# One more group's message layer moved from the first to the second edge phase, and a start that is issued in another order

## The chip, the cores and the metric

The kernel runs on one core of a Trainium2 chip. The metric is the device time of one execution in microseconds (us). PE is the matrix engine (TensorE), DVE VectorE, ACT ScalarE, POOL GpSimd, and SP the SyncE engine, which here only issues transfers.

## What is computed

A message-passing layer over 25000 nodes with 256 features and 12500 edges, followed by a layer norm:

```python
feat  = concatenate([x[dst], x[src], edge_attr], axis=1)      # 12500 x 768
h     = silu(feat @ w_full1.T + b_full1) @ w_full2.T + b_full2
score = sigmoid(bn(h, gamma_int, beta_int))                   # bn over all edges
m     = silu(feat @ w_n1.T + b_n1) @ w_n2.T + b_n2
out   = segment_sum(score * m, dst, 25000)
x     = layernorm(x + relu(x + bn(out, gamma_bn, beta_bn)))   # bn over all nodes
```

The score of every edge needs the statistics of `h` over all edges, so the work falls into a first edge phase (which makes `h`), a second (score, message, sum by receiver), and a pass over the nodes.

## The kernel before, in words

The edges are cut into 24 groups of 512 (`G = 24`) and a tail of 212; two groups, an even and an odd one, make one of `NP = 12` pairs. Every product is done as three matmuls on a high and a low part of each operand (`x_hi`, `x_lo`, `w1h_hi`, ...). A group's 768 features are six chunks of 128 (`KC = 6`). A layer 1 is 36 matmuls of 512 columns: 6 chunks, 2 halves of the output, 3 products. A layer 2 is 12, 2.75 us in the profile.

**Start.** SP loads the edge indices (`idx_raw`) and then the weights (`w1_raw`, `w2_raw`). DVE and PE turn the indices; POOL copies a group's indices into `cur` and gathers node rows with indirect DMAs (`gather`, L428). Sixteen weight units are transposed by PE (L893), rounded by ACT (L481, the high part) and subtracted by DVE (L655, the low part). Between its first two gathers POOL reorders the weights of the edge features (`w1_edge`, L439).

**First edge phase** (`body` in `edges_pe`, one call per pair position `p`). PE does: layer 1 of `h` for the even group, layer 2 of `h` for the odd group before it, layer 1 of the message for the even group (`w1m`), layer 2 of `h` for the even group, layer 1 of `h` for the odd group. Between the chunks of one layer 1 it transposes the gathered rows of the next group (L906; chunks 0 to 3 are node features, 4 and 5 edge features that DVE transposes at L719). ACT rounds each turned chunk (L493), DVE makes its low part (L668). The message layer 1 of the odd groups is not done here: ACT copies their turned features to `x32` (L497) and SP writes them to HBM (`x_turned`, L356). SP also writes the zeros of the result table, two pieces of 1 MB a pair (L312). Results of a pair stay in one of `U = 7` places of `units`; five pairs go to HBM and come back in the second phase (L404).

**Second edge phase** (`body2`). For each group PE does layer 2 of the message, the message's transposes (L1021) and `combine` (L1037), which sums messages of equal receivers within a group. The first half of a pair's two groups also carries three chunks of the message layer 1 of the next pair's odd group, the second half the other three (`l1_b`); their features are read back by SP (L369). ACT copies the sums out (`take_sums`, L601), and POOL adds them to the table in HBM with four indirect DMAs a group (L467). POOL starts a group's adds only when those of the group before have landed (`added`), since two groups may share a receiver. `take_sums(g)` waits until the adds of group g-2 have landed, since `sums` has two places.

**Node pass.** The table is read, transposed and squared for the statistics, and then every row of `x` is normalised and written. It waits for the last add.

Each engine runs its own list in program order; semaphores tie them together.

Of the kernel before, what the change touches and what calls it, by code (L numbers as in the profile page):

```python
# [11 lines left out]
P = 128  # L12
# [18 lines left out]
def gnn_program(nc, x, src, dst, edge_attr, w_full1, b_full1, w_full2, b_full2,  # L31
# [31 lines left out]
    x_dram = nc.dram_tensor("x_turned", (NP, 2, P, HALF * GE), F32, kind="Internal").ap()  # L63
# [25 lines left out]
    with ctx:  # L89
# [108 lines left out]

        def pair_at(p):

            return p + U if p < OUT else (p - OUT + 1) % U

        def home(r):

            return (r + OUT - 1) % U
# [34 lines left out]

        c_ident, c_ones, c_mask = sem("c_ident"), sem("c_ones"), sem("c_mask")
        c_zero, c_idx = sem("c_zero"), sem("c_idx")
        idx_in, w1_in, w2_in, vec_in = sem("idx_in"), sem("w1_in"), sem("w2_in"), sem("vec_in")
        idx_float, idx_turned, idx_ready = sem("idx_float"), sem("idx_turned"), sem("idx_ready")
        w_ordered, w_turned, w_hi, w_lo = sem("w_ordered"), sem("w_turned"), sem("w_hi"), sem("w_lo")
        cur_ready, lane_made = sem("cur_ready"), sem("lane_made")
# [5 lines left out]
        spilled = [sem("spilled0"), sem("spilled1")]  # L252
        x_used, l1h_front, l1h_last = sem("x_used"), sem("l1h_front"), sem("l1h_last")
# [14 lines left out]
        TURN, L2 = 4, 6  # L268
        FRONT, BACK = 0, 2
# [13 lines left out]
        def edges_sp(sp, early):  # L283
            sp.wait_ge(c_idx, 1)
            last = (NT - 1) * P
            for i, v in enumerate((dst, src)):
                sp.dma_start(idx_raw[0:NT - 1, i, :], v[0:last].rearrange("(t p) -> t p", p=P)).then_inc(idx_in, 16)
                sp.dma_start(idx_raw[NT - 1:NT, i, 0:E - last],
                             v[last:E].rearrange("(o p) -> o p", o=1)).then_inc(idx_in, 16)

# [24 lines left out]
            for b in range(2):  # L315
                sp.dma_start(w1_raw[:, b, :, :], w1[b].rearrange("(c m) k -> m c k", m=P)).then_inc(w1_in, 16)
# [3 lines left out]
            sp.wait_ge(w1_in, 32)  # L320
# [11 lines left out]

            sp.wait_ge(turned, KC)
# [3 lines left out]
            for p in range(NP):  # L337
                zeros(2 * p)
                zeros(2 * p + 1)
# [11 lines left out]
                if p < NP - 1:  # L351
# [6 lines left out]

                    sp.wait_ge(e_turned, e_turned_to(at(p, 1), KC - 1))
# [8 lines left out]
            def features(r, half):  # L368
                sp.dma_start(x32[:, half * HALF:(half + 1) * HALF, :].rearrange("p k e -> p (k e)"),  # L369
                             x_dram[r, half]).then_inc(x32_in[half], 16)  # L370
# [15 lines left out]
            for g in range(G + 1):  # L386

                sp.wait_ge(sums_ready, g + 1)
                if g > 0:
                    sp.wait_ge(added, 64 * g)  # L390
# [1144 lines left out]
```

## Time and profile before

| | us |
|---|---|
| median of 3 runs | 972.86 (971.29 to 976.55) |
| the profiled execution | 970.78 |
| its span, first to last instruction | 969.0 |
| PE busy | 884.8 (91%) |
| DVE, ACT, POOL busy | 649.3, 568.3, 411.5 |
| first edge phase, PE's first full-width layer 1 to its last | 33.8 to 444 |
| adds to the table, first issue to last landing | 462.5 to 728 |
| node pass | 728 to 969 |

The profiled execution took 1.8 us more than its span; differences in the span are taken over to the time one for one. A busy PE means that its matmuls, which overlap, leave no hole; it is not a measure of speed.

### The profile page before, as it was taken

Reading aid. Unit: us, or ns where it says so; the run is one execution under the profiler, and the core shown is the slowest. Engines: PE = TensorE matmul, PEld = TensorE weight load, DVE = VectorE, ACT = ScalarE, POOL = GpSimd, SP = SyncE. Lnnn points to the kernel's source line nnn. Section 1 sums busy time; section 2 is a strip of 40 time slices with the busy share of each in tenths; the row PEclk is TensorE's granted clock in tenths of the full one; section 3 lists DMA queues with packets and bytes.
Section 4 is the critical chain, followed back from the end, with each engine's and each line's share of the span. In section 5 each row is a group of like instructions: output and inputs, shape, how many; then the busy total and the mean of one; then the engine's idle time right before and its main releaser. Section 6 shows DMA issues by size and latency. Waiting matters only on the chain.

```text
span 969.0 us, 15112 instructions
## 1 busy us (share of the span) xinstructions
PE 884.8 (91%) x4878; PEld 737.7 (76%) x4878; DVE 649.3 (67%) x1704; ACT 568.3 (59%) x1273; POOL 411.5 (42%) x438
## 2 busy tenths in 40 slices
PE   4999999999999999999999999999606889899993
PEld 3888888888888888887888888888606668787772
DVE  3455565665657566568777777767405997888996
ACT  3344445435443543535767766567215995998997
POOL 5754363445436345300566666666560001223222
PEclk9999999999999999999999999999857999999997
DMA  7998898899669669832587888776459984998995
GB/s 167 249 274 233 253 290 261 246 251 305 158 191 293 191 181 245 244 103 77 127 196 179 208 207 190 180 187 112 58 76 348 421 324 157 363 348 308 347 336 236
DMA packets 166054, 220.91 MB, mean 228 GB/s; under 512 B 63717, under 2 KB 128499, under 8 KB 165995
## 3 DMA queue, kind: packets, MB, share of 16 engines
q1 hardware_dynamic: 137128, 157.54, 51.5%
q0 software_dynamic: 23488, 38.42, 20.3%
q10 hardware_dynamic: 5378, 24.29, 6.1%
q8 instruction: 21, 0.34, 0.1%
q14 instruction: 39, 0.31, 0.1%
HBM read 130.43 MB, written 89.78 MB: 227 GB/s over the span
## 4 chain that ended last, share of the span: by engine, by line
PE 57%; DMA 20%; POOL 13%; issue 5%; DVE 2%; ACT 2%; SPq 0%; POOLq 0%; ACTq 0%; DVEq 0%
PE bank L924 32%; POOL node_table L467 12%; DMA node_table<-sums,cur 10%; PE bank L932 8%; PE bank L1283 7%; DMA rest<-node_table 5%; PE bank L906 4%; DMA rest<-in_x 3%; PE bank L1294 2%; PE bank L1256 1%; PE bank L1290 1%; POOL land L428 1%; DMA xr<-in_x 1%; DMA g<-in_src 1%; DMA out_rows<-xr 1%
## 5 line engine op out<-in xcount | busy, mean ns | idle before, releaser
L428 POOL DMA_INDIRECT land<-in_x,cur x196 | 191.2, 976 | 58.9 <-issue 52.1
L467 POOL DMA_INDIRECT node_table<-sums,cur x98 | 160.5, 1637 | 118.8 <-DMA node_table<-sums,cur 60.4
L668 DVE TENSOR_TENSOR x_lo<-bank,x_hi 128x512 fp32r<-128x512 f32 (+1 forms) x102 | 68.1, 669 | 92.4 <-ACT x L497 49.6
L924 PE MATMUL bank<-x_hi,w1h_hi 128*128 128x512 f32 (+1 forms) x300 | 122.1, 407 | 0.7 <-DVE x_lo L668 0.7
L924 PE MATMUL bank<-x_hi,w1m_hi 128*128 128x512 f32 (+1 forms) x300 | 122.4, 408 | 0.0
L493 ACT ACTIVATE x_hi<-bank 128x512 fp32r<-128x512 f32 (+1 forms) x102 | 59.3, 583 | 104.9 <-PE bank L906 104.9
L924 PE MATMUL bank<-x_lo,w1h_hi 128*128 128x512 f32 (+1 forms) x300 | 117.6, 392 | 0.0
L924 PE MATMUL bank<-x_hi,w1h_lo 128*128 128x512 f32 (+1 forms) x300 | 117.4, 391 | 0.0
L924 PE MATMUL bank<-x_hi,w1m_lo 128*128 128x512 f32 (+1 forms) x300 | 116.5, 388 | 0.0
L924 PE MATMUL bank<-x_lo,w1m_hi 128*128 128x512 f32 (+1 forms) x300 | 115.8, 386 | 0.0
L1283 PE MATMUL bank<-work,rest 128*128 128x128 f32 x680 | 86.4, 283 | 7.3 <-DMA rest<-in_x 4.1
L1283 PEld LDWEIGHTS bank<-work,rest 128*128 128x128 f32 x680 | 79.9, 195 | 16.1 <-issue 8.0
L514 ACT ACTIVATE g<-bank,b1c 128x512 f32<-128x512 f32 (+1 forms) x50 | 30.9, 670 | 89.1 <-PE bank L924 89.1
L601 ACT ACTIVATE sums<-bank 128x1024 f32<-128x1024 f32 (+2 forms) x26 | 25.2, 974 | 85.0 <-PE bank L1037 52.1
L1310 POOL TENSOR_SCALAR rest<-rest,row_rstd,row_shift 128x256 f32<-128x256 f32 x63 | 34.5, 557 | 87.5 <-DVE row_shift L1428 87.5
L1037 PE MATMUL bank<-msg_hi,same 128*128 128x256 f32 x243 | 61.6, 291 | 9.6 <-DVE msg_lo L797 8.9
L924 PEld LDWEIGHTS bank<-x_hi,w1h_lo 128*128 128x128 f32 x300 | 56.9, 190 | 13.3
L924 PEld LDWEIGHTS bank<-x_hi,w1h_hi 128*128 128x128 f32 x300 | 57.0, 190 | 12.2 <-DVE x_lo L668 1.1
L1389 DVE SCALAR_TENSOR_TENSOR rest<-bank,rest 128x256 f32<-128x256 f32 x160 | 66.1, 416 | 0.0
L423 POOL COPY cur<-idx 128x8 int32<-128x8 int32 (+1 forms) x25 | 4.7, 188 | 144.2 <-PE bank L906 136.2
L924 PEld LDWEIGHTS bank<-x_hi,w1m_lo 128*128 128x128 f32 x300 | 56.3, 188 | 12.2
L924 PEld LDWEIGHTS bank<-x_lo,w1h_hi 128*128 128x128 f32 x300 | 57.1, 190 | 11.0
(196 smaller groups left out, 2144.8 us busy)
## 6 DMA issues: line engine op xcount, KB each, us to landing
node_table<-zero SPq DMA_DIRECT2D x25, 1024.0 KB, 11.1
rest<-node_table SPq DMA_DIRECT2D x34, 640.0 KB, 11.2
rest<-in_x SPq DMA_DIRECT2D x32, 640.0 KB, 6.9
out_rows<-rest ACTq DMA_DIRECT2D x30, 640.0 KB
x_turned<-x SPq DMA_DIRECT2D x22, 768.0 KB, 4.4
x<-x_turned SPq DMA_DIRECT2D x22, 768.0 KB, 4.3
land<-in_edge_attr SPq DMA_DIRECT2D x96, 128.0 KB, 6.2
drow<-in_dst SPq DMA_DIRECT2D x48, 256.0 KB, 5.8
```

What stands on the lines that cost most here:

```text
L428: pool.indirect_dma_start(out=land[0:r, slot, kind, t, :], out_offset=None, in_=x, in_offset=bass.IndirectOffsetOnAxis(ap=cur[0:r, slot, k ...
L467: pool.indirect_dma_start(out=table, out_offset=bass.IndirectOffsetOnAxis(ap=cur2[0:r, g % 2, t:t + 1], axis=0), in_=sums[0:r, g % 2, t, : ...
L493: act.activation(x_hl[0][:, k, 0:n], bank[:, TURN + k % 2, 0:n], ACT.Copy).then_inc(hi_ready, 1)
L514: act.activation(g32[:, c, 0:n], bank[:, first + c, 0:n], ACT.Silu, bias=b1c[:, H, c:c + 1]).then_inc(silu_h, 1)
L668: dve.tensor_tensor(x_hl[1][:, k, 0:n], bank[:, TURN + k % 2, 0:n], x_hl[0][:, k, 0:n].bitcast(F32), ALU.subtract).then_inc(lo_ready, 1)
L906: last = pe.transpose(bank[:, TURN + k % 2, t * P:t * P + r], land[0:r, slot, kind, t, half * P:(half + 1) * P], ident[0:r, 0:r])
L924: last = pe.matmul(bank[:, first + c, 0:n], w[wi][:, k, c * P:(c + 1) * P], x_hl[vi][:, k, 0:n], start=(k == 0 and j == 0), stop=(k == KC ...
L932: last = pe.matmul(bank[:, L2 + c, 0:n], w[wi][:, k, c * P:(c + 1) * P], v[vi][:, k, 0:n], start=(i == 0), stop=(i == 3 * MC - 1))
L1037: last = pe.matmul(edge_banks(FRONT)[0:ra, a, :], same[0:rows[b], odd, same_at[b] + a * P:same_at[b] + a * P + ra], msg_hl[v][0:rows[b], b ...
L1283: pe.matmul(z[0:n, i * P:(i + 1) * P], turned_t[:, i * n:(i + 1) * n], diag[:, h * P:(h + 1) * P], start=(not whole and i * P % 512 == 0), ...
L1310: last = pool.tensor_scalar(y, y, one(row_rstd, q, j), one(row_shift, q, j), ALU.mult, ALU.add)
L1389: dve.scalar_tensor_tensor(out=xs[:, row(j)], in0=z[0:n, row(j)], scalar=0.0, in1=xs[:, row(j)], op0=ALU.max, op1=ALU.add, accum_out=one(r ...
```

## The change

Three things are done.

1. At pair position `LEFT = 10` of the first phase (groups 22 and 23) the even group's message layer 1 is left out. Its turned features are copied to `x32` and written to HBM as well, in a new row of `x_turned`, and a thirteenth task of the second phase (`TASKS = NP + 1`) does that layer 1 there. The order of pairs and their places in `units` change with it, and the reloaded pairs are now 6 to 10 instead of 7 to 11.
2. At that position the odd group's chunks, which had been turned between the chunks of the layer that is left out, are turned in part within the even group's layer 1 (chunks 0 and 1) and in part after the layer 2 (chunks 2 and 3). The zeros of that position are written after the odd group's features.
3. At the start ACT issues the index transfers, and also loads the first two groups' indices straight into `cur` in pieces of 4 bytes, so that POOL's first two gathers do not wait for the turned indices. SP begins with the weights. `w1_edge` is reordered by DVE ahead of its weight units, and the turning of the indices stands between the weight units.

The core of the diff:

```diff
+        LEFT, KEPT = NP - 2, U - 1
+        LEFT_G = 2 * (NP - 1)
...
@@ edges_act, the start @@
+            for i, v in enumerate((dst, src)):
+                for t, r in enumerate(TAIL):
+                    act.dma_start(cur[0:r, 0, i, t:t + 1], v[G * GE + t * P:G * GE + t * P + r].rearrange("(p o) -> p o", o=1),
+                                  allow_slow_non_contiguous=True).then_inc(cur_in[0], 16)
+            for i, v in enumerate((dst, src)):
+                g = group(0, 0)
+                act.dma_start(cur[:, 1, i, :], v[g * GE:(g + 1) * GE].rearrange("(t p) -> p t", p=P),
+                              allow_slow_non_contiguous=True).then_inc(cur_in[1], 16)
+            act.wait_ge(c_idx, 1)
+            last = (NT - 1) * P
+            for i, v in enumerate((dst, src)):
+                act.dma_start(idx_raw[0:NT - 1, i, :], v[0:last].rearrange("(t p) -> t p", p=P)).then_inc(idx_in, 16)
...
@@ edges_pool, the start @@
+            gather(-1, 1)
+            gather(0, 0)
             pool.wait_ge(idx_ready, 3)
-            gather(-1, 1)
-
-            pool.wait_ge(w1_in, 32)
...
-            gather(0, 0)
...
@@ edges_sp, pair positions @@
+                if p == LEFT:
+                    sp.wait_ge(left_ready, KX)
+                    for half in range(2):
+                        sp.wait_ge(e_turned, e_turned_to(at(p, 0), KC - 1))
+                        sp.dma_start(x_dram[NP, half],
+                                     x32[:, half * HALF:(half + 1) * HALF, :].rearrange("p k e -> p (k e)")).then_inc(left_out[half], 16)
+                else:
+                    zeros(2 * p)
+                    zeros(2 * p + 1)
...
@@ round_chunk on ACT, turn_edges on DVE @@
+                    if p == LEFT and odd:
+                        act.wait_ge(left_out[k // HALF], 16)
...
+                if p == LEFT and odd:
+
+                    dve.wait_ge(left_out[1], 16)
...
@@ body in edges_pe @@
                 for k in range(KC):
                     last = l1_h(2 * p + 1, FRONT, k, GE)
-                last.then_inc(l1h_front, 1)
+                    if left:
+                        last.then_inc(x_used, 1)
+                        if k < 2:
+                            turn_odd(p, k)
+                if not left:
+                    last.then_inc(l1h_front, 1)
                 l2_h(2 * p, REST if is_first(p, 1) else GE)
...
+                if not left:
+                    for k in range(KC):
+                        layer1(BACK, w1m, k, GE).then_inc(x_used, 1)
+                        turn_odd(p, k)
+                    l2_h(2 * p + 1, GE)
...
                 for k in range(KC):
...
+                    if left:
+                        turn_odd(p, k + 2)
                     last = l1_h(2 * p + 2, BACK, k, GE)
+                    if left and k == 1:
+                        l2_h(2 * p + 1, GE)
...
@@ edges_pe, the end of the second phase @@
+            a = LEFT_G - 2
+            l1_b(NP - 1, range(HALF))
+            l2_m(a + 1)
+            l1_b(NP - 1, range(HALF, KC))
+            combine(a, 0)
+            turn_message(a + 1)
+            l1_b(NP, range(HALF))
+            l2_m(a + 2)
+            combine(a + 1, 1)
+            turn_message(a + 2)
+            l1_b(NP, range(HALF, KC))
+            combine(a + 2, 0)
...
```

How the instructions stand on an engine, before and now, at three places. **The start, on ACT** (`w1h_hi`, `w1m_hi`, `w2h_hi` are rounded weights, `bank` is PSUM). Before:

```order
L475 ACT_TABLE_LOAD
L475 ACTIVATE unread_act<-ident 128x1
L481 ACTIVATE w1h_hi<-bank 128x256 x4
L481 ACTIVATE w1m_hi<-bank 128x256 x4
L481 ACTIVATE w2h_hi<-bank 128x256 x2
L481 ACTIVATE w2m_hi<-bank 128x256 x2
L481 ACTIVATE w1h_hi<-bank 128x256 x2
```

Now:

```order
L510 DMA cur<-in_dst 128x1
L510 DMA cur<-in_dst 84x1
L510 DMA cur<-in_src 128x1
L510 DMA cur<-in_src 84x1
L514 DMA cur<-in_dst 128x4x1
L514 DMA cur<-in_src 128x4x1
L519 DMA g<-in_dst 97x128
L520 DMA g<-in_dst 1x84
L519 DMA g<-in_src 97x128
L520 DMA g<-in_src 1x84
L506 ACT_TABLE_LOAD
L506 ACTIVATE unread_act<-ident 128x1
```

Ten transfers stand ahead of the table load and of the first rounding of a weight; the same four index transfers were SP's before.

**Pair position 10 of the first phase, on PE**: the end of the layer 2 of the odd group before (`w2h`), and what follows it (`land` holds gathered rows). Before:

```order
L932 MATMUL bank<-g_hi,w2h_hi 128x512
L932 MATMUL bank<-g_lo,w2h_hi 128x512
L932 MATMUL bank<-g_hi,w2h_lo 128x512
L924 MATMUL bank<-x_hi,w1m_hi 128x512
L924 MATMUL bank<-x_lo,w1m_hi 128x512
L924 MATMUL bank<-x_hi,w1m_lo 128x512
L924 MATMUL bank<-x_hi,w1m_hi 128x512
L924 MATMUL bank<-x_lo,w1m_hi 128x512
L924 MATMUL bank<-x_hi,w1m_lo 128x512
L906 MATMUL bank<-ident,land 128x128 x4
L924 MATMUL bank<-x_hi,w1m_hi 128x512
```

Now:

```order
L1012 MATMUL bank<-g_hi,w2h_lo 128x512
L986 MATMUL bank<-ident,land 128x128 x4
L1004 MATMUL bank<-x_hi,w1h_hi 128x512
L1004 MATMUL bank<-x_lo,w1h_hi 128x512
L1004 MATMUL bank<-x_hi,w1h_lo 128x512
L1004 MATMUL bank<-x_hi,w1h_hi 128x512
L1004 MATMUL bank<-x_lo,w1h_hi 128x512
L1004 MATMUL bank<-x_hi,w1h_lo 128x512
L986 MATMUL bank<-ident,land 128x128 x4
L1004 MATMUL bank<-x_hi,w1h_hi 128x512
L1004 MATMUL bank<-x_lo,w1h_hi 128x512
```

The 36 `w1m` matmuls are gone; the odd group's turns stand between chunks of its own layer 1, behind the two that moved ahead of this layer 2.

**The end of the second phase, on ACT**, from the score of group 22 on (`gm` is the silu of the message layer 1, `x_hi` a rounded chunk of features that were read back, `sums` the copy that POOL adds). Before:

```order
L583 ACTIVATE score<-units,h_shift,h_scale 128x512 x2
L601 ACTIVATE sums<-bank 128x1024
L592 ACTIVATE msg_hi<-bank 128x1024
L571 ACT_TABLE_LOAD
L571 ACTIVATE gm<-bank,b1c 128x512 x2
L583 ACT_TABLE_LOAD
L583 ACTIVATE score<-units,h_shift,h_scale 128x512 x2
L601 ACTIVATE sums<-bank 128x1024
L592 ACTIVATE msg_hi<-bank 128x1024
L583 ACTIVATE score<-tail_h,h_shift,h_scale 128x212 x2
L601 ACTIVATE sums<-bank 128x1024
```

Now:

```order
L637 ACTIVATE score<-units,h_shift,h_scale 128x512 x2
L625 ACT_TABLE_LOAD
L625 ACTIVATE gm<-bank,b1c 128x512 x2
L617 ACTIVATE x_hi<-x 128x512 x3
L655 ACTIVATE sums<-bank 128x1024
L646 ACTIVATE msg_hi<-bank 128x1024
L637 ACT_TABLE_LOAD
L637 ACTIVATE score<-units,h_shift,h_scale 128x512 x2
L655 ACTIVATE sums<-bank 128x1024
L646 ACTIVATE msg_hi<-bank 128x1024
L617 ACTIVATE x_hi<-x 128x512 x3
L637 ACTIVATE score<-tail_h,h_shift,h_scale 128x212 x2
```

The first silu moved ahead of the copy of group 20's sums, and three chunks more stand ahead of that copy; three more chunks stand behind the copy of group 21's.

## Rows read from the trace of the kernel before

**Rows 1.** Chain that ended last, in order of time: start, length, what, count.

```profile
371.98 11.20 PE bank L924 x48
432.87 8.42 PE bank L924 x36
...
478.56 1.56 POOL node_table L467
...
712.95 1.57 POOL node_table L467
```

**Rows 2.** Waits of POOL: total us, times, longest.

```profile
POOL node_table L467 <- DMA node_table<-sums,cur: 60.4, 21, 3.3
POOL node_table L467 <- ACT sums L601: 32.6, 3, 21.9
```

**Rows 3.** Windows: start:end length, busy of PE PEld DVE ACT POOL, clock, DMA.

```profile
20.00:24.00 4.00, 3.27 (x17) 3.07 (x18) 1.06 (x4) 0.93 (x3) 3.07 (x4) 0.69 0.94 137
540.00:660.00 120.00, 120.00 (x686) 104.88 (x685) 90.91 (x190) 79.54 (x105) 76.23 (x56) 1.00 0.80 185
690.00:720.00 30.00, 7.23 (x32) 6.32 (x30) 3.76 (x12) 5.44 (x8) 18.92 (x15) 0.62 0.54 74
```

**Rows 4.** Timeline of the start: start, length, engine, line, what, [idle before].

```profile
0.82 1.28 ACT L475 ACT_TABLE_LOAD   x1 [0.82 <-PEq L1524]
1.15 0.36 SPq L287 DMA_DIRECT2D g<-in_dst  x1
2.43 2.29 SPq L288 DMA_DIRECT2D g<-in_src  x1
5.22 0.47 SPq L316 DMA_DIRECT2D units<-in_L_gnn_w_n  x1
8.51 0.29 DVE L643 CAST g<-g 128x256 f32<-128x256 int32 x1 [8.51 <-DMA g<-in_src]
9.48 0.43 DVE L646 CAST idx<-bank 128x98 int32<-128x98 f32 x2 [0.68 <-PE bank L879]
12.33 6.75 PE L893 MATMUL bank<-ident,units 128*128 128x128 f32 x32 [2.89 <-DMA units<-in_L_gnn_w_n]
13.48 1.70 DVE L655 TENSOR_TENSOR w1h_lo<-bank,w1h_hi 128x256 fp32r<-128x256 f32 x4 [3.20 <-ACT w1h_hi L481]
15.64 1.42 POOL L439 COPY units<-units 128x256 f32<-128x256 f32 x4
19.27 0.75 DVE L655 TENSOR_TENSOR w1m_lo<-bank,w1m_hi 128x256 fp32r<-128x256 f32 x2
26.27 0.95 POOL L428 DMA_INDIRECT land<-in_x,cur  x1 [0.30 <-issue]
29.85 0.66 PE L906 MATMUL bank<-ident,land 128*128 128x128 f32 x4 [0.64 <-DMA land<-in_x,cur]
```

**Rows 5.** DMA from 0 to 45 us: queue (packets, MB, share); issue (KB, landing).

```profile
q1 hardware_dynamic: 15572, 6.73, 61.4%
units<-in_L_gnn_w_n SPq DMA_DIRECT2D x1, 768.0 KB, 7.1
```

**Rows 6.** Timeline near pair position 10: POOL's last gather, ACT's silu.

```profile
368.43 0.95 POOL L428 DMA_INDIRECT land<-in_x,cur  x1 [0.30 <-issue]
375.35 1.25 ACT L514 ACTIVATE g<-bank,b1c 128x512 f32<-128x512 f32 x2
```

**Rows 7.** Page, DMA issues: write of turned features, median us to landing.

```profile
x_turned<-x SPq DMA_DIRECT2D x22, 768.0 KB, 4.4
```

**Rows 8.** Timeline: group 19 combined and scattered; last unit reload and its first reader.

```profile
659.72 1.03 PE L1021 MATMUL bank<-ident,msg 128*128 128x128 f32 x8
672.04 1.62 POOL L467 DMA_INDIRECT node_table<-sums,cur  x1 [2.76 <-DMA node_table<-sums,cur]
629.02 0.38 SPq L404 DMA_DIRECT2D units<-unit_dram  x1
645.04 1.51 ACT L583 ACTIVATE score<-units,h_shift,h_scale 128x512 f32<-128x512 f32 x2
```

More of the change, by code:

```diff
@@ L487, in round_chunk @@
                     act.wait_ge(x_used, KC * (at(p, odd) - 1) + k + 1)
+                left = p == LEFT and not odd
                 if p >= 0 and k >= KX:
@@ L501, in silu_of_h @@
                 first = FRONT
-                if not odd or p < 0:
-                    act.wait_ge(l1h_front, p + 2)
+                if p == LEFT and not odd:
+                    act.wait_ge(x_used, KC * i + KC)
+                elif not odd or p < 0:
+                    act.wait_ge(l1h_front, p + 2 - (p > LEFT))
                 else:
@@ L622, in edges_act @@
                     score_of(b)
-                if r + 1 < NP:
-                    for k in range(HALF, KC):
-                        high_chunk(r + 1, k)
+                for k in range(HALF, KC):
+                    high_chunk(r + 1, k)
                 score_of(a + 2)
+                if r >= NP - 2:
+                    silu_of_b(r + 1)
+                if r == NP - 2:
+                    for k in range(HALF):
+                        high_chunk(r + 2, k)
                 if r > 0:
@@ L667, in rest_chunk @@
                     dve.wait_ge(x32_ready, KX * p + k + 1)
+                if p == LEFT and not odd:
+                    dve.wait_ge(left_ready, k + 1)
                 dve.tensor_tensor(x_hl[1][:, k, 0:n], bank[:, TURN + k % 2, 0:n],
@@ L735, in edges_dve @@
                 turn_edges(p, 1)
+                for k in range(2 if p == LEFT else 0):
+                    rest_chunk(p, 1, k, 1)
                 split_h(p, 0)
-                for k in range(KC):
+                for k in range(2 if p == LEFT else 0, KC):
                     rest_chunk(p, 1, k, p < NP - 1)
@@ L754, in split_m @@
                 n, r, odd = width(g), g // 2, is_odd(g)
-                if not odd and U <= r < NP:
-                    dve.wait_ge(unit_in[r - U], 16 * 3)
+                if not odd and reloaded(r):
+                    dve.wait_ge(unit_in[r - KEPT], 16 * 3)
                 if g > 0:
@@ L875, in edges_pe @@
         def edges_pe(pe):
-            pe.wait_ge(idx_float, 1)
             pe.wait_ge(c_ident, 2)
-            for i in range(2):
-                last = pe.transpose(bank[:, 0, i * P:i * P + NT], idx_f[0:NT, i, :], ident[0:NT, 0:NT])
-            last.then_inc(idx_turned, 1)
-            pe.wait_ge(w1_in, 32)
             for u, (layer, b, k) in enumerate(units_w):
+                if (layer, k) == (1, 0):
+                    pe.wait_ge(w1_in[b], 16)
+                if u == IDX_TURN:
+                    pe.wait_ge(idx_float, 1)
+                    for i in range(2):
+                        last = pe.transpose(bank[:, 0, i * P:i * P + NT], idx_f[0:NT, i, :], ident[0:NT, 0:NT])
+                    last.then_inc(idx_turned, 1)
                 if u == units_w.index((2, 0, 0)):
@@ L1061, in body2 @@
                 a, b = 2 * r, 2 * r + 1
-                more = not (isinstance(r, int) and r + 1 >= NP)
-                if more:
-                    l1_b(r + 1, range(HALF))
+                l1_b(r + 1, range(HALF))
                 l2_m(b)
@@ L1067, in body2 @@
                 turn_message(b)
-                if more:
-                    l1_b(r + 1, range(HALF, KC))
+                l1_b(r + 1, range(HALF, KC))
                 l2_m(a + 2)
```

163 lines of the change are left out of this document (96 added, 67 removed).

## The prediction

> **What bounds the kernel now.** I read the chain of waits in order of time first, then POOL's waits, then windows and the timeline of single places. The chain shows three regimes. From 33.8 to 444 us it is one unbroken run of PE's layer 1 and layer 2 matmuls: PE itself is the bound, and every matmul taken out there comes off the end. In [rows 1], 48 layer-1 matmuls take 11.20 us and 36 take 8.42, so one costs 0.234 us. From 478.56 us to the last add, the chain is POOL's indirect adds and their landing: group 1 starts at 478.56, group 23 at 712.95 [rows 1], which is 22 periods of 10.65 us. POOL's waits say the same: 21 of 24 times it waits for its own adds to land, and only 3 times for ACT's sums [rows 2]. So after the second group PE is not the bound there, though the windows show it busy for all 120 of 120 us from 540 to 660 [rows 3]. That is the trap of this profile: PE looks full and is ahead of what it feeds. At the end it runs out of work: 7.23 us busy out of 30 from 690 to 720 [rows 3]. From 728 us on comes the node pass, which the change leaves alone.
>
> How far ahead PE is decides the case. The combine of group 19 ends where the next transposes begin, at 659.72 us, and POOL takes up group 19 at 672.04 [rows 8]: 12.3 us, more than a period.
>
> **The change, part by part.**
>
> *The message layer 1 of group 22.* 36 matmuls of 0.234 us leave the first phase: 8.4 us less on the path, as long as nothing stalls PE at that pair position. Three things could.
> (a) The odd group's rows are needed earlier. PE's run of 36 at position 10 begins at 374.8 us (the last 36 of the 48 in [rows 1]), and the first odd chunk is now turned after 6 of them, at 376.2, not after a layer 1 and a layer 2 more. POOL issued the last gather of that group at 368.43 [rows 6]. At the start of the kernel a last gather issued at 26.27 had landed by 29.8, when PE went on [rows 4]; 3.5 us more gives 372. That leaves 4 us.
> (b) ACT and DVE wait for the even group's features to be written out (`left_out`) before they overwrite `x32`. The last even chunk is turned two chunks (2.8 us) ahead of 374.8, and with a rounding and a copy behind it I put it ready at 373.2; a write lands in 4.4 us in the median [rows 7], so it is done at about 378. ACT comes to that copy after its silu at 375.35 to 376.6 [rows 6]. It loses about 1 us, but PE asks for these two chunks only after the layer 1 and a layer 2, some 12 us after 374.8. Cost nothing; the cover is those 12 us, and the cost is one for one once the write takes over 10 us longer.
> (c) ACT copies four more chunks in the stretch where PE turns the even group. For the odd groups it does the same beside the same turns, and the chain shows PE unbroken there.
> The zeros that SP issues later at this position go out in the 60 us before POOL's first add. I take 8.4, with 0 to 2 us of stall as bounds.
>
> *The same layer 1 in the second phase.* 8.4 us more of PE, all before the combine of group 22. I rebuilt the order of PE, ACT and DVE from the end of group 19's combine (time 0; POOL starts group 19 at 12.3, 21 at about 33, 22 at 43, 23 at 53). Three chunks of group 22, layer 2 of 21, three chunks of 22 and combine 20 end at 14.4. Then ACT's silu and the three chunks of group 23 hold PE for about 0.5, and combine 21 ends at 25. PE then waits about 3 us, because ACT's next three chunks stand behind its copy of sums 21 and the rounding of message 22; combine 22 ends near 36 and combine 23 near 46. POOL needs them at 33, 43 and 53: each is 6 to 8 us early. So the layer costs nothing here; it is hidden by the lead, and would cost 1 for 1 with a lead below about 6 us. The whole second phase starts 8.4 us earlier with its own pace unchanged. The units that come back from HBM are asked for one pair earlier; the last was issued at 629.02 and its next reader would be the score at 645.04 [rows 8], so 16 us less a landing. The two more reads of features fall beside adds that had none beside them before. From group 1 to group 19 (478.56 to 672.04) a period is 10.75 us, from 19 to 23 (to 712.95) it is 10.23 [rows 1, 8]; two periods that get a read cost at most 1.0 us, and 0 if it was the reloads of units that made the difference. I take 0.5.
>
> *The start.* SP's first transfer was issued at 1.15 us, the second weight transfer at 5.22, after four index transfers of which one took 2.29 [rows 4]. Without them the weights go out about 3.6 us earlier. PE's first weight transpose waited for them until 12.33, DVE began its sixteen units at 13.48 and ended at 20.02 (19.27 and 0.75): 6.54 us [rows 4]. What DVE does after the weights have landed is now: two of the four reorderings (1.42 us on POOL for four, so 0.7), 6.54 us of units, and the index casts moved between them (0.29 at 8.51, 0.43 at 9.48, and the small ones behind them, 1.1 in all by my estimate) [rows 4], 8.35 together, against 7.7 before. So the preparation ends 3.6 - 0.65 = 2.95 us earlier if the weights are not slowed. They share the DMA engines with 1448 pieces of 4 bytes. No row prices such a piece. Mean packets cost 61.4% of 16 engines over 45 us for 15572 packets [rows 5], 28 ns each, so the pieces take up to 41 engine-us, 2.5 us of all sixteen; nothing, if they fill idle slots. I take 1.0, nearer to nothing since the weights took 7.1 us to land after their issue [rows 5] and much of that was latency and not load. That leaves 2.0.
> PE also waited 0.64 us at 29.85 for the gather [rows 4]. The gathers now need only `cur`. Indices issued at 2.43 were used at 8.51, 6.1 us later [rows 4]; with this, POOL could start at about 8.8 us, needs 5 us for the tail, 8.75 to the last issue and 3.5 to land: 26.4, before PE gets there (29.2 - 2.0). So 2.6 us in all. Bounds: 0 if ACT's ten issues delay its rounding (a rival below); 3.6 plus 1.5 for the clock at most, since PE ran at a granted 0.69 from 20 to 24 us [rows 3], a mix of its two levels 1.2 and 2.4 GHz, and may be at the higher one sooner.
>
> **The sum.** Against the profiled execution: 970.78 - 8.4 - 2.6 + 0.5 = 960.3 us. That execution lies 2.1 us under the median of the three runs, so I go up by 0.7, to **961.0 us**.
>
> **The rivals.**
> 1. *The start gives little or nothing*, the layer does. Either the small pieces slow the weights by the full 2.5 us: then the start gives 2.95 - 2.5 + 0.64 = 1.1, and the time is 962.5. Or ACT's ten issues, which stand ahead of its first rounding, are slow: three on SP took the 1.28 us from 1.15 to 2.43, the fourth 2.29 [rows 4]. At 1 us each ACT is free at 0.8 + 10 + 1.28 (its table load, now behind them [rows 4]) = 12.1, and with a rounding, 6.54 and 1.1 the preparation ends near 20.2, as before: 963.6. For it: pieces of 4 bytes, on a second queue, at the moment when the weights come. Against: the weights took 7.1 us after their issue [rows 5], so there is latency to hide in.
> The Trainium skill, page "DMA: Bandwidth & Descriptors", section "Issuing engines are not separate DMA queues", speaks for the first half of it: transfers started by different engines end on the same 16 DMA engines and interleave, and only the sequencer's time to issue is saved. By that rule the start would be worth the 1.1 us and not the 2.6; no row before has both queues busy at once, so the trace does not decide it.
> 2. *The layer comes back in the second phase.* If the lead at group 19 were not there, POOL would wait for combines 21 to 23, and the 8.4 us return: 970.8 - 2.6 + 0.7 = 968.9, no change. Against: the lead of 12.3 us.
> 3. *Slower*: ACT's issues at the far end. From about 2.5 us an issue on, ACT is free at 27 us, the preparation ends near 35 instead of 20.0, and the 15 us lost outweigh the 8.4: about 978. For it: the one row of 2.29. Against: the three of 1.28 together.
> 4. *Position 10 stalls*: the gather lands late, with DMA engines well loaded there. The first 4 us are slack, then it costs one for one; 8 us late, a stall of 4, gives 965.
>
> **How the numbers follow.** Forecast 0.57, rival 1 0.22, rival 4 0.07, rival 2 0.09, slower 0.05. Half a per cent, 4.9 us, is what a measurement of this kernel can tell from no change. The forecast, rival 1 and most of rival 4 are faster by more: 0.85; rival 2 and the rest of 4: 0.10; slower 0.05. The range takes the largest start and no stall (970.8 - 8.4 - 5.1 = 957.3) at its low end, and at its high end the second half of rival 1 with 2 us of stall, 1.0 at the reads and the 2.1 of the median: 970.8 - 8.4 + 5.1 = 967.5, taken as 967. So 957 to 967, which leaves out rivals 2 and 3.
>
> **What would show it.** In the profile after: PE's first weight transpose near 7 us instead of 12.33 (it now waits for the first transfer alone); the first full-width layer 1 near 31 instead of 33.8; at position 10 no idle PE; POOL's group 1 near 467.5 instead of 478.56, its periods still about 10.6, and its waits still for its own adds; PE less idle in the last 30 us of adds. I am wrong if POOL waits for ACT's sums in groups 20 to 23, if DVE's first weight unit is later than 13.48 us, or if PE waits for `land` or `x_lo` around 366 us.

## The result, and the profile after

The changed kernel takes 967.31 us in the median of 9 executions (965.54 to 971.53), the kernel before 974.04 (971.05 to 979.67) beside it on the same chip: ratio 0.9934, 95% interval 0.9911 to 0.9956. It is faster, by 6.4 us by the ratio; the forecast was 961.0, its range 957 to 967. The profiled execution of after took 967.31 us (span 965.6), that of before 970.78 (span 969.0), so between the two traces only 3.4 us are to be found. The experiments below ask why the medians lie further apart.

Picked lines of the chain of waits after, in order of time (start us, us, what):

```profile
5.18 4.20 ACTq L520
9.75 7.41 DMA g<-in_src
36.61 9.73 PE bank L1004 x48
374.83 4.20 PE bank L1004 x18
381.31 5.60 PE bank L1004 x24
427.39 8.42 PE bank L1004 x36
...
473.07 1.56 POOL node_table L498
```

Against [rows 1]: the first full body starts at 36.61 instead of 33.80 (+2.81), the last layer-1 run of the first phase at 427.39 instead of 432.87, so -8.29 within the first phase, and POOL's group 1 at 473.07 instead of 478.56. The chain now runs first over issues on ACT's queue that were not there.

Picked lines of the start's timeline (engine with q: its DMA issues; in brackets the idle time before, and who ended it), ACT, then DVE, then PE:

```profile
4.65 0.50 ACTq L519 DMA_DIRECT2D g<-in_dst  x1
5.18 4.20 ACTq L520 DMA_DIRECT2D g<-in_dst  x1
9.40 0.32 ACTq L519 DMA_DIRECT2D g<-in_src  x1
9.75 1.72 ACTq L520 DMA_DIRECT2D g<-in_src  x1
11.50 1.28 ACT L506 ACT_TABLE_LOAD   x1 [11.50 <-issue]
...
13.30 1.42 DVE L721 TENSOR_TENSOR w1h_lo<-bank,w1h_hi 128x256 fp32r<-128x256 f32 x4 [4.35 <-ACT w1h_hi L527]
17.18 0.29 DVE L709 CAST g<-g 128x256 f32<-128x256 int32 x1 [1.77 <-DMA g<-in_src]
21.65 0.85 DVE L721 TENSOR_TENSOR w1m_lo<-bank,w1m_hi 128x256 fp32r<-128x256 f32 x2 [0.20 <-ACT w1m_hi L527]
...
6.27 1.94 PE L973 MATMUL bank<-ident,units 128*128 128x128 f32 x8 [6.27 <-DMA units<-in_L_gnn_w_full]
13.87 2.37 PE L973 MATMUL bank<-ident,units 128*128 128x128 f32 x10 [5.66 <-DVE w1h_lo L721]
```

The weights came early (PE's first transpose at 6.27, before 12.33 [rows 4]). But ACT's table load, and so its first rounding, stands behind ten issues, two of which took 4.20 and 1.72 us for 336 bytes each. DVE's first unit came at 13.30, 0.18 us earlier than before, waited 1.77 us more for the indices, and the preparation ended at 22.50 (before 20.02 [rows 4]).

POOL's waits, and the windows at the end of the adds (columns as in [rows 2] and [rows 3]):

```profile
POOL node_table L498 <- DMA node_table<-sums,cur: 61.1, 21, 3.9
POOL node_table L498 <- ACT sums L655: 32.6, 3, 21.9
```

```profile
540.00:660.00 120.00, 120.00 (x689) 105.03 (x688) 89.40 (x185) 82.06 (x107) 78.11 (x56) 1.00 0.79 189
690.00:720.00 30.00, 9.98 (x64) 8.03 (x63) 7.62 (x22) 5.55 (x8) 18.77 (x16) 0.76 0.54 75
```

POOL still waits for its own adds 21 times and for ACT's sums 3 times, as in [rows 2]: the layer that moved here did not become a wait. Yet group 23 starts at 709.36, 236.3 us after group 1; before it was 234.4 [rows 1]. The sum of the two traces: +2.8 at the start, -8.3 in the first phase, +1.9 in the adds, +0.2 behind them, -3.4 in all.

### The profile page after: what moved, and what is told of

Same layout as the page of the kernel before. It is cut to its first block, busy times and chain, and to the rows that moved or that the text cites. A ratio compares the mean times of both kernels' runs of the same rounds, so it can differ in the third digit from the quotient of the medians.

```text
span 965.6 us, 15094 instructions
## 1 busy us (share of the span) xinstructions
PE 883.5 (91%) x4878; PEld 735.7 (76%) x4878; DVE 652.6 (68%) x1714; ACT 574.4 (59%) x1284; POOL 411.6 (43%) x432
## 4 chain that ended last, share of the span: by engine, by line
PE 57%; DMA 21%; POOL 12%; issue 5%; DVE 2%; ACT 2%; ACTq 1%; POOLq 0%; SPq 0%; DVEq 0%
PE bank L1004 32%; POOL node_table L498 12%; DMA node_table<-sums,cur 10%; PE bank L1012 8%; PE bank L1389 7%; DMA rest<-node_table 5%; PE bank L986 5%; DMA rest<-in_x 3%; PE bank L1400 2%; PE bank L1362 1%; PE bank L1396 1%; DMA g<-in_src 1%; DMA xr<-in_x 1%; DMA out_rows<-xr 1%; DVE bank L1491 1%
## 5 line engine op out<-in xcount | busy, mean ns | idle before, releaser
L465 POOL DMA_INDIRECT land<-in_x,cur x196 | 191.1, 975 | 65.5 <-issue 52.4
L1004 PEld LDWEIGHTS bank<-x_hi,w1m_hi 128*128 128x128 f32 x300 | 56.5, 188 | 13.0 <-DVE x_lo L825 3.3
L1004 PEld LDWEIGHTS bank<-x_lo,w1m_hi 128*128 128x128 f32 x300 | 56.6, 189 | 9.5
```

What stands on the lines that cost most here:

```text
L465: pool.indirect_dma_start(out=land[0:r, slot, kind, t, :], out_offset=None, in_=x, in_offset=bass.IndirectOffsetOnAxis(ap=cur[0:r, slot, k ...
L1004: last = pe.matmul(bank[:, first + c, 0:n], w[wi][:, k, c * P:(c + 1) * P], x_hl[vi][:, k, 0:n], start=(k == 0 and j == 0), stop=(k == KC ...
```

## The experiments

A ratio is to the kernel before on the same chip. "Groups 16 to 22" is the time from POOL's first add of group 16 to its first of group 22. In five profiles without the left layer (three of before, the start alone, before with a wait) it is 62.3 to 62.8 us; the way from group 1 to 16 is 161.0 to 161.7. "First body" is PE's first full-width layer 1.

**The layer alone**: the change with the start of before.

```
-            gather(-1, 1)
-            gather(0, 0)
             pool.wait_ge(idx_ready, 3)
+            gather(-1, 1)
...
-            sp.wait_ge(land_x[1], 128)
```

The last line is a wait of SP for the first full group's gather ahead of the third group's edge rows. The change brings it, though the description of the change above does not name it; here it is left out.

> The changed kernel with the start of the kernel before: indices on SP, POOL's own index copies and weight reorder, one semaphore for each weight. Theory (the start lost what the message layer gained in part): the first body starts at 33.8 us as before, position 10 has no idle time, group 1 of the second phase comes 8.3 us earlier than before (near 470.3), and the adds give back about 2 us behind group 14; so 6 us faster than before by the profiles, 9 us by medians, about 3 us faster than the changed kernel. Rival (the start costs nothing by itself, the 2.8 us at the first body being caught up later): the same as the changed kernel within 1 us.

971.28 us, ratio 0.9981 (0.9955 to 1.0007). The theory failed: the layer without the new start is 4 us slower than the change, not 3 faster. Its profile shows why. PE and SP in the start:

```profile
35.12 1.11 PE L971 MATMUL bank<-ident,land 128*128 128x128 f32 x4 [7.75 <-DMA land<-in_x,cur]
...
24.96 2.21 SPq L321 DMA_DIRECT2D land<-in_edge_attr  x4
27.21 8.32 SPq L338 DMA_DIRECT2D node_table<-zero  x2
```

The first full body starts at 41.30. POOL issued the last gather of the first full group at 26.34, as in before (26.27 [rows 4]); it landed 8.7 us later instead of 3.5. Meanwhile SP had put the third group's edge rows (four transfers of 128 KB) and 2 MB of zeros on the same DMA engines; in before's profiled execution SP came to that point at 26.79. That the one delays the other is tested below, by SP's wait.

**The start alone**: the kernel before with the new start.

```
+            gather(-1, 1)
+            gather(0, 0)
             pool.wait_ge(idx_ready, 3)
-            gather(-1, 1)
```

> The kernel before with the changed start alone; the message layer stays in the first phase. Theory (start): the first body starts near 36.6 us as in the changed kernel, 2.8 us later, and all later places 2.8 us later, 973.6 us for a kernel before of 970.8 (+2 to +3.5 us). Rival (the start's loss is made up at the first groups): within 1 us of the kernel before.

973.24 us, ratio 0.9994 (0.9973 to 1.0015). First body at 35.84, 2.0 us later than in the profile of before, and so the time by profile is 973.28 against 970.78. By the medians it is no loss. Profile and median disagree about before, so before was profiled again.

**Before, and the layer alone, profiled again** (no edit).

> The kernel before once more, one profile. Theory (the start of before has a race between POOL's last gather issue and SP's zero fill, and the profile shown ahead of the prediction is one of the early ones, at 970.78 us against a median of 974): an execution near 974 to 977 waits 4 to 8 us for the landing of the first full group in place of 0.64, first body near 37 to 41; one near 970 waits 1 us or less. Rival (the spread lies elsewhere): first body at 33.8 whatever the time.

> The layer alone once more, one profile. Theory: its time follows its first body, as in the kernel before: 33.8 and about 965, or 38 to 41 and 970 to 973. Rival: its adds or its node pass make the difference.

> The kernel before, a third profile. Theory (the first body of before moves with the order of SP's fill and POOL's last gather: 33.80 and 37.09 in two profiles): 33 to 38, the later the earlier SP's third edge rows were issued ahead of 26.8 us. Rival: 33.8 or 37.1 with SP's issue anywhere.

Before took 974.93 us with the first body at 37.09 and a wait of 2.87 us for the gather, and 970.54 with 33.67 and 0.61. The layer alone had the first body at 40.76 and 978.67 us: late again, but 5.6 us more than its first profile, and those lie in the node pass. SP's issues in the two profiles of before, first that of 974.93:

```profile
26.23 1.92 SPq L295 DMA_DIRECT2D land<-in_edge_attr  x4
28.19 4.27 SPq L312 DMA_DIRECT2D node_table<-zero  x2
```

```profile
26.70 1.92 SPq L295 DMA_DIRECT2D land<-in_edge_attr  x4
28.66 4.53 SPq L312 DMA_DIRECT2D node_table<-zero  x2
```

Five profiles in one line: SP at 26.79, 26.70, 26.23, 24.96, 24.66 us goes with a gather that lands 3.53, 3.42, 5.07, 8.74, 8.44 us after its last issue, and with a wait of PE for it of 0.64, 0.61, 2.87, 7.75, 7.52. So the start of before is a race, and the profile on which the prediction rests shows one of its early ends. A start of 36.6 is 2.8 us later than that end, and 0.5 earlier than the one seen at 974.93.

**SP's wait alone**: before, and the layer alone, with the one line of the change that takes the race away.

```
+            sp.wait_ge(land_x[1], 128)
             sp.wait_ge(turned, KC)
             edge_rows(group(0, 1), 0)
```

> The kernel before with one line of the change: SP waits until the first full group's gather has landed ahead of the third group's edge rows and the zero fill. Theory (without the wait SP's 2 MB of zeros race with the gather: 3.53 us from its last issue to its landing in the profile of before, 8.74 us in that of the layer alone): the gather lands within 5 us of its last issue in every execution, first body at 33.2 to 35 us, and the spread of the times shrinks from 11 us to about 5; the median 2 to 4 us below the kernel before. Rival (the spread comes from the adds and the node pass): median and spread as before, within 1 us.

> The layer alone (start of the kernel before) with SP's wait for the first full group's gather ahead of the third edge rows and the zero fill. Theory (of the start's edits the wait alone is what the changed kernel gained; weights first and the issues on ACT lost 2.8 us by the profiles): the gather lands within 5 us of its last issue, first body near 35 as in the kernel before with that wait, and the time is 3 to 6 us below the layer alone and within 1.5 us of the changed kernel, or faster. Rival (the gain of the whole start over the layer alone lies in the other edits): within 1.5 us of the layer alone.

> The layer alone with SP's wait, once more, one profile. Its first profile had the first body at 36.26 us and 964.66 us in all, the lowest of 12 executions with a median of 970.6. Theory (the start is settled by the wait, and the rest of the spread lies in the adds and the node pass): first body again at 35 to 37 us, and a time above 968 shows a node pass or adds longer by the difference. Rival (the wait does not settle the start): first body at 39 or later.

The last issue of the gather and its landing, in the layer alone, in the layer alone with the wait, and in before with the wait:

```profile
26.34 8.74 DMA land<-in_x,cur
26.41 4.45 DMA land<-in_x,cur
26.23 3.44 DMA land<-in_x,cur
```

So the race is shown: with SP held back the gather lands early, in the second profile of the layer with the wait too (4.42). The first body comes at 36.26 and 36.20 with the layer (without the wait 41.30 and 40.76), and at 35.31 in before, a little outside the 33.2 to 35 expected. That is 1.5 us later than in before's early profile, though the gather landed no later; the last section says what else is in it. In the medians the wait doesn't show: 973.39, ratio 0.9985 (0.9960 to 1.0011), and 970.63, 0.9966 (0.9940 to 0.9992), within the uncertainty of the kernels without the wait. Neither gain of 2 us and more is seen, and the times still spread over 7.5 and 9.7 us. The second profile of the layer with the wait says what covers it: same kernel, same first body, last group of adds begun at 718.8 in both, and 964.66 us against 971.47. The windows of the two (columns as in [rows 3]):

```profile
840.00:900.00 60.00, 56.94 (x380) 46.82 (x380) 52.73 (x260) 54.53 (x209) 18.75 (x31) 0.97 0.93 330
900.00:970.00 70.00, 47.62 (x312) 38.01 (x312) 51.97 (x251) 55.88 (x214) 17.11 (x31) 0.91 0.74 276
```

```profile
840.00:900.00 60.00, 55.13 (x369) 45.41 (x368) 51.48 (x254) 53.23 (x205) 18.26 (x30) 0.97 0.92 329
900.00:970.00 70.00, 52.27 (x342) 41.50 (x341) 56.26 (x273) 60.37 (x229) 18.23 (x33) 0.91 0.82 298
```

The slower one has done less by 900 us and more after. The node pass, which no kernel here changes, took 242.7 to 251.8 us from the last group's first add to the end, with its reads from HBM on the chain. In this one kernel it took 244.1 and 250.9 us: that alone moves a single execution more than SP's wait does. One thing stays open: with the wait the layer alone has the first body and the adds of the changed kernel, and yet its median lies 3 us above it (the intervals touch).

**What holds ACT's issues.** Indices first on ACT; indices on SP behind the weights; weights only when the indices have landed.

```
 # indices first
+            act.dma_start(idx_raw[0:NT - 1, i, :], ...)      # ahead of the six transfers into cur
 # indices on SP, behind the weights
+            sp.dma_start(idx_raw[0:NT - 1, i, :], ...)
-            act.dma_start(idx_raw[0:NT - 1, i, :], ...)
 # weights last
+            sp.wait_ge(idx_in, 64)
             for b in range(2):
                 sp.dma_start(w1_raw[:, b, :, :], ...)
```

> The changed kernel, but ACT issues the four index transfers ahead of the six short ones. Theory A1 (a single row is slow to issue wherever it stands): 4.2 and 1.7 us again, first rounding near 12.9, the indices land 4 us earlier, the tail's gathers 4 to 7 us later; the time within 1.5 us of the changed kernel. Theory A2 (the 4-byte pieces ahead of it fill ACT's queue and the row's issue waits for room): the four index issues take 3.5 us together as on SP before, the first rounding comes 2 to 3 us earlier, near 10; the preparation ends 2 to 4 us earlier, and the first full group waits for gathers that end near 27.

> The changed kernel, but the four index transfers are issued by SP behind the four weight transfers, in time that SP waits for the weights; ACT keeps the six short ones of the first two gathers. Theory A (ACT's issues of the two single rows of 84 indices, 4.20 and 1.72 us, hold back its first rounding and the indices): first rounding near 7 to 9 us in place of 12.9, DVE's first unit near 9.5 in place of 13.3, no wait for the indices, preparation ends near 18 in place of 22.5, first body near 32.6 in place of 36.6: about 4 us faster than the changed kernel (3 to 5.5). Theory B (the order of DVE's work and the half-speed matmuls of the first groups set the start): less than 1 us.

> The changed kernel, but SP issues the weights only when the four index transfers have landed. Theory H1 (the 1448 short pieces ahead of them on ACT's queue make the row issues slow): 4.2 and 1.7 us again. Theory H2 (the issues wait because the weights hold the DMA engines): all four index issues together take under 3.5 us, as on SP in the kernel before; the weights go out near 11 us, the preparation ends near 26, and the time is about 3 us longer than the changed kernel.

Indices first: 971.79 us, ratio 0.9980 (0.9955 to 1.0005). Neither theory held; the single row took 0.47 us as second issue and 6.84 as fourth, and the first body moved to 40.40.

```profile
1.71 0.47 ACTq L512 DMA_DIRECT2D g<-in_dst  x1
2.22 0.46 ACTq L511 DMA_DIRECT2D g<-in_src  x1
2.71 6.84 ACTq L512 DMA_DIRECT2D g<-in_src  x1
```

On SP: 967.01 us, 0.9922 (0.9895 to 0.9948); the rows took 4.14 and 3.13 us there, so it isn't ACT's queue, nor short pieces ahead of them in the same queue. ACT was free at 4.6, but the indices landed at 15.9, PE waited 4.28 us for their cast, and the first body came at 34.87: 1.7 us of the 4 expected. Weights last:

```profile
3.77 0.37 ACTq L520 DMA_DIRECT2D g<-in_dst  x1
4.17 0.61 ACTq L521 DMA_DIRECT2D g<-in_dst  x1
4.81 0.27 ACTq L520 DMA_DIRECT2D g<-in_src  x1
5.11 2.50 ACTq L521 DMA_DIRECT2D g<-in_src  x1
```

With the same short pieces ahead of it the first row takes 0.61 us instead of 4.20, and all four 3.84 instead of 6.82 (a little over the 3.5 expected); the transfers into `cur` land in 2.1 and 2.2 us instead of 6.5 and 6.4. So the weights, which were on the DMA engines when ACT issued, make 3.0 of these 6.82 us. What holds the last of the four for 2.3 to 2.5 us with no weights about (2.29 in [rows 4]) is open. At 972.91 us, a single execution, that order is 5.6 us slower than the changed kernel: the first transpose comes at 17.09.

**The indices' cast later**, on top of the indices on SP.

```
-        IDX_CAST, IDX_TURN, IDX_COPY = 5, 9, 10
+        IDX_CAST, IDX_TURN, IDX_COPY = 12, 14, 15
```

> The kernel with the index transfers on SP behind the weights, and the cast of the indices behind 12 weight units in place of 5, their turn and copies behind 14 and 15. There the cast waited for the indices and PE for the cast, 4.28 us, as they landed at 15.85 us. Theory (the indices' landing is the last bound of the preparation): no wait for the cast, preparation ends near 18 in place of 21.2, first body near 32 in place of 34.9, 2 to 3.5 us faster than with the early cast and 3 to 5 us faster than the changed kernel. Rival (the gathers set the start: tail landed near 19, first full group near 27 to 28): PE waits for the landing of the gathers, the gain is below 1 us.

964.79 us, ratio 0.9897 (0.9869 to 0.9926). First body at 32.76, 2.1 us earlier; the preparation ends at 18.9. The gain is the one expected, but the landing is still waited for:

```profile
8.82 1.41 DVE L721 TENSOR_TENSOR w1h_lo<-bank,w1h_hi 128x256 fp32r<-128x256 f32 x4
15.65 0.29 DVE L709 CAST g<-g 128x256 f32<-128x256 int32 x1 [1.74 <-DMA g<-in_src]
```

**The adds' loss.** The change also moved SP's last four reads of features: they no longer wait until the adds of the group before have landed (the description of the change does not name this either). Two runs: that wait put back ("the reads behind the adds", which puts them ahead of the next group's); and the left layer's own reads cut to 64 KB (its message then runs on old features).

```
-                if 0 < g and new < NP - 1:
+                if 0 < g:
                     sp.wait_ge(added, 64 * g)
 # small reads
+                if group_of_task(t) == LEFT_G:
+                    sp.dma_start(x32[:, half * HALF, 0:P], x_dram[NP, half][:, 0:P])
```

> The changed kernel, but SP waits for the adds of the group before ahead of every feature read, as in the kernel before; so the two reads in one period near group 16 come apart. The adds from the first of the chain to the last but one group took 233.9 us (mean of two profiles) without the left layer and 237.0 (mean of four) with it. Theory R1 (the doubled read in one period crowds the adds): groups 16 to 22 take 62.5 us as without the layer, in place of 64.8, about 2 us faster than the changed kernel. Theory R2 (it is the added reads as such, wherever they stand): 64.8 stays, within 0.5 us. Theory R3 (the reads come too late for the tail of the second phase): PE's two waits for x_lo grow beyond 3 us and the time is 1 us or more longer.

> The changed kernel, but the two reads of the left group's features fetch 64 KB each in place of 768 KB; its message layer so runs on old features, and the output leaves that group's message wrong. Theory R (the bytes of the added reads lengthen the adds): groups 16 to 22 take 62.5 us in place of 64.8, and the chain of the adds 235 in place of 237. Rival (it is the left layer's work on PE, ACT and DVE, or the order of the tail): 64.8 and 237 stay.

Groups 16 to 22 took 62.6 us with the reads behind the adds, and 64.0 with small reads in the changed order; ten profiles with the layer and the changed order have 63.6 to 65.5, mean 64.5. The 62.6 lies with the profiles without the layer and outside the ten, so the place counts; the 64.0 lies among the ten, so an effect of the bytes is not shown. SP and POOL in the changed kernel, then in the one with the reads behind the adds:

```profile
645.03 0.33 SPq L327 DMA_DIRECT2D drow<-in_dst  x1
646.15 0.32 SPq L400 DMA_DIRECT2D x<-x_turned  x1
...
645.78 1.57 POOL L498 DMA_INDIRECT node_table<-sums,cur  x1 [3.90 <-DMA node_table<-sums,cur]
656.76 1.57 POOL L498 DMA_INDIRECT node_table<-sums,cur  x1 [2.54 <-DMA node_table<-sums,cur]
```

```profile
645.89 0.32 SPq L400 DMA_DIRECT2D x<-x_turned  x1
...
646.60 1.71 POOL L496 DMA_INDIRECT node_table<-sums,cur  x1 [2.67 <-DMA node_table<-sums,cur]
656.96 2.07 POOL L496 DMA_INDIRECT node_table<-sums,cur  x1 [2.69 <-DMA node_table<-sums,cur]
```

A read issued 0.7 us ahead of a group's first add costs nothing that shows; issued 0.4 us behind it, this one period is 10.98 instead of 10.36 (10.78 in before, where the read also stands ahead), and the six periods together are 2 us longer. By the medians, 967.66 us and 0.9938 (0.9905 to 0.9971) for the reads behind, 968.06 and 0.9948 (0.9913 to 0.9984) for the small ones, 2 us can't be seen.

**The changed kernel profiled again** (no edit).

> The changed kernel once more, one profile. Theory (its start no longer races): first body at 36 to 37.5 us, groups 16 to 22 near 64.7, the rest of the time's difference in the node pass. Rival (its start has a spread of its own): first body off by over 2 us from 36.6.

968.43 us, first body at 35.77, groups 16 to 22 64.0: its start stays within 0.9 us of the first profile, its last group of adds begins 0.9 us earlier, and the node pass takes 248.2 us against 246.2.

**Indices on SP, cast late, reads behind the adds**, together.

> The kernel with the indices on SP and their cast late, and the feature reads behind the adds as in the kernel before. Theory: first body near 32.8, chain of the adds 235.2 in place of 237.9, so 2 us faster than with the late cast alone: near 962 to 963 where the kernel before is at 974.5. Rival (the reads' place is worth nothing in the medians, as the one edit alone against the changed kernel): within 0.7 us of it.

963.51 us, 0.9907 (0.9871 to 0.9944), the lowest median of all; first body at 33.49, groups 16 to 22 62.8, again as without the layer. Against the late cast alone the intervals overlap wholly. Both are about 9 to 10 us faster than the kernel before; some 3 us of that is beyond the change, but these intervals overlap with that of the change too. What the traces show is a first body 3.1 and 3.9 us earlier.

## Why the prediction was wrong, point by point

*The message layer of group 22 in the first phase* (-8.4): measured -8.29, no stall at position 10, PE without idle time from 366 to 434. Right, with all three covers. The way from the first body to POOL's group 1 is 444.8 us in before and in the start alone, and 436.5 in the changed kernel and in the layer alone.

*The same layer in the second phase* (free): right, lead included. POOL's waits are as before, and groups 20 to 22 wait for their own adds. Group 23's wait is put down to ACT's sums, 2.87 us, as in before (2.86); but that copy had ended at 702.23, 7.1 us ahead, so it was the landing there too. ACT began the copies behind combines 21, 22 and 23 at 679.58, 690.25 and 701.21, and POOL's adds began 8.2 to 8.9 us later (6 to 8 were forecast). PE's wait for `x_lo` was 3.0 us, of the 3 forecast.

*The reads beside the adds* (+0.5, at most 1.0): mis-sized. By the two traces +1.9; over all profiles with and without the layer 2.0 in groups 16 to 22 and 0.6 ahead of them (mean 162.1 against 161.5). The prediction counted two more reads; what costs is that the change issues the last four reads inside a group of adds, where all stood ahead of it before.

*The start* (-2.6): the step that failed; it was +2.8 in the traces. The preparation was to end near 18.1 and ended at 22.50. The weights did come early: PE's first transpose at 6.27, near the 7 forecast. The step went wrong where it put ACT's ten issues at nothing and left them to a rival, by "three on SP took the 1.28 us", though the fourth in the same row took 2.29, and where it moved the casts of the indices between the weight units without a wait for the indices. In their place the runs show issues of 4.20 and 1.72 us, ten issues in 10.65, a first rounding at 12.90, and a wait of 1.77 us for indices whose last transfer went out at 9.75 (2.43 in before). That landing took 7.41 us from its issue, and still 6.86 with the weights held back, so the indices came late mostly because they were issued late. With the index transfers on SP and the cast later, the preparation ends at 18.9, within 1 us of the forecast: that shows these two terms to be the cause of its late end. The first body then comes at 32.76, still later than the 31. Of the forecast's own signs, DVE's first unit at 13.30 was just under the 13.48 that was to prove it wrong; the first body at 36.61 missed the 31.

Rival 1 in its second half (ACT at 1 us an issue, 963.6) was the nearest: ten issues in 10.65 us. But it ended with the preparation as before, and the wait for the indices came on top. Its first half was backed by the Trainium skill, "DMA: Bandwidth & Descriptors", section "Issuing engines are not separate DMA queues". That transfers of different engines interleave on the same DMA engines fits the runs, yet the burden fell the other way: the second weight transfer landed in 7.1 us as before [rows 5], and the small transfers into `cur` in 6.5 instead of 2.1. That the time to initiate a transfer is usually small beside the transfer did not hold here: 4.20 us for a row of 336 bytes, and 1.72 of 7.41 us for the last.

*The base* (the profiled execution plus 0.7): a second miss. It was put at 971.5; the profiled execution was an early end of before's race, and the median beside after is 974.04. In the three profiles of before the time less the first body is 937.0, 936.9 and 937.8 us, so a median of 974 stands for a first body near 37, if the rest is as in these three; only one of them shows it (37.09). Against that the change's 36.61 and 35.77 are no loss, and 974.0 - 8.3 + 2.6 (the adds) with the start near nothing is 968.3, against 967.31. The medians of the parts (layer alone -1.9, start alone -0.6, both -6.4) fit this: the layer alone keeps the race and was seen at its late end twice, 41.30 and 40.76. This account is argued from few profiles. The layer alone with SP's wait does not fit it: its median should lie near the changed kernel's and lies 3 us above. Why the layer alone falls to the late end more often than before does isn't settled; in both its profiles PE ran the tail group at the full clock, where all three of before ran part of it at half. Before with SP's wait had the full clock there too, so it is not the layer's doing alone.

The measured 967.31 lies just above the range, whose high end was added up to 967.5 and then set at 967. That it comes so near says little: of what that end allowed for, the 2 us of stall did not come, the reads took 2.6 instead of 1.0, and the median lay 3.3 us above the profiled execution instead of 2.1.

## What to carry to other kernels

Before a term rests on one profiled execution, see how far that execution lies from the median, and look for two queues whose order at one point is decided by a microsecond: such a race makes the profile one sample of several. A transfer moved to another engine's queue is to be priced with what is on the DMA engines when it is issued, not by what it cost where it stood; a compute engine with its first work behind ten issues waits for all of them. And in this kernel a read beside a chain of dependent adds was free ahead of a group's first add, not behind it.

## What the runs showed of the hardware that was not expected

A faster PE went with a slower start. In the layer alone PE turned the tail group at a granted clock of 1.00. SP waits for these turns, so it could issue its edge rows and the fill behind them 1.8 and 1.6 us earlier than in before, where PE's clock was 0.50 from 22 to 24 us; the gather landed 5.3 us later. The windows of before, then of the layer alone:

```profile
22.00:24.00 2.00, 2.00 (x11) 2.00 (x11) 0.38 (x1) 0.35 (x1) 1.39 (x3) 0.50 0.88 140
```

```profile
22.00:24.00 2.00, 2.00 (x19) 1.83 (x18) 0.76 (x2) 0.70 (x2) 1.39 (x3) 1.00 0.84 109
```

The wait for the gather costs a second time. In before with SP's wait the gather landed at 29.67, no later than in before (29.80). But PE had the tail group done sooner, at the full clock, and stood idle for 2.42 us; behind that its four transposes took 1.03 us instead of 0.66, and its matmuls of 212 columns 0.42 instead of 0.27 until 33.0, at a granted clock of 0.50 (before: 1.00):

```profile
29.73 1.03 PE L907 MATMUL bank<-ident,land 128*128 128x128 f32 x4 [2.42 <-DMA land<-in_x,cur]
30.95 0.42 PE L925 MATMUL bank<-x_hi,w1m_lo 128*128 128x212 f32 x1
```

From these transposes to the first body it is 3.95 us in before's early profile, 5.58 here and in the profile at 974.93, and 6.18 in the layer alone (idle 0.64, 2.42, 2.87 and 7.75 us before). So of the 3.3 us by which the start at 974.93 is late, half is the gather and half the clock.

And the clock row can hide a slow stretch: in the changed kernel the stretch from 24 to 28 us reads 1.00, while its matmuls of 212 columns take 0.42 us, as those of before under 0.50, and not the 0.27 that they take at 1.00:

```profile
26.00:28.00 2.00, 2.00 (x11) 2.00 (x11) 0.38 (x1) 0.65 (x2) 0.19 (x1) 1.00 0.20 79
```

```profile
26.46 0.42 PE L1004 MATMUL bank<-x_hi,w1h_hi 128*128 128x212 f32 x1
```
